# One comparison with row numbers in PSUM, where there were five with numbers in SBUF

**Profile.** One profiled execution on the slowest core, in us unless ns is written; L12 is line 12 of the kernel. 1 busy time (PEld: TensorE's weight loads), 2 busy tenths in 40 slices (PEclk: granted clock), 3 DMA queues, 4 the chain that ended last, 5 costly groups with the idle time before them and its releaser, 6 DMA issues.

```text
span 7131.1 us, 197658 instructions
## 1 busy us (share of the span) xinstructions
PE 7049.2 (99%) x61790; PEld 6531.2 (92%) x61790; DVE 6512.7 (91%) x11103; ACT 5356.6 (75%) x16509; POOL 5312.3 (74%) x5527
## 2 busy tenths in 40 slices
PE   7999999999999999999999999999999999999999
PEld 7999999999999799999999999979999999999997
DVE  8999999999999799999999999979999999999997
ACT  6777777777777577777777777757777777777775
POOL 6777777777777677777777777767777777777775
PEclk9999999999999999999999999999999999999999
DMA  2111111111111111111111111111111111111111
GB/s 67 33 32 32 32 33 32 32 32 33 32 32 32 28 32 32 32 32 32 32 33 32 32 32 32 33 27 32 32 32 32 32 32 32 32 32 33 32 32 30
DMA packets 620034, 232.59 MB, mean 33 GB/s; under 512 B 431106, under 2 KB 619055, under 8 KB 619732
## 3 DMA queue, kind: packets, MB, share of 16 engines
q1 hardware_dynamic: 444596, 186.77, 10.0%
q0 software_dynamic: 175392, 45.25, 8.4%
HBM read 225.53 MB, written 5.94 MB: 32 GB/s over the span
## 4 chain that ended last, share of the span: by engine, by line
POOL 28%; PE 27%; issue 17%; DVE 13%; DMA 11%; DVEq 2%; POOLq 0%; ACT 0%; SPq 0%; ACTq 0%
POOL zxs L438 28%; PE ps_p L531 22%; DMA zxs<-h_table,src_s 6%; DVE zxs L949 5%; DMA src_s<-in_src 4%; DVE picked L922 3%; PE ps_g L560 3%; DVE hots_a L863 2%; DVEq L970 2%; DVE zxs L945 1%; PE ps_g L578 1%; DVE x_all L989 1%; PE ps_p L633 0%; PE ps_p L635 0%; PE ps_g L576 0%
## 5 line engine op out<-in xcount | busy, mean ns | idle before, releaser
L438 POOL DMA_INDIRECT zxs<-h_table,src_s x5481 | 5255.6, 959 | 1738.5 <-issue 1602.6
L531 PE MATMUL ps_p<-h_split,hots_a 125*128 125x320 f32 x23490 | 3647.4, 312 | 19.6 <-DVE hots_a L863 9.5
L531 PEld LDWEIGHTS ps_p<-h_split,hots_a 125*128 125x128 f32 x23490 | 3461.4, 188 | 21.0 <-DVE hots_a L863 10.3
L680 ACT ACTIVATE hots_b<-code_s,rowpart_neg 125x256 fp32r<-125x256 f16 x3915 | 1651.9, 498 | 1580.1 <-PE ps_p L531 1562.6
L531 PE MATMUL ps_p<-h_split,hots_b 125*128 125x320 f32 x15660 | 2505.4, 314 | 0.0
L531 PEld LDWEIGHTS ps_p<-h_split,hots_b 125*128 125x128 f32 x15660 | 2299.0, 188 | 175.5 <-issue 175.5
L694 ACT ACTIVATE onehot<-iota,fact_s 128x32 f32<-128x32 f32 x9396 | 2066.2, 306 | 6.1 <-DMA fact_s<-x_all 6.1
L949 DVE TENSOR_TENSOR zxs<-ps_g,zxs 128x1536 f32<-128x1536 f32 x783 | 1376.3, 1758 | 296.7 <-DMA zxs<-h_table,src_s 245.6
L922 DVE TENSOR_TENSOR picked<-ps_p,masks 128x960 f32<-128x960 f32 (+1 forms) x1566 | 1544.2, 986 | 43.2 <-issue 12.7
L863 DVE TENSOR_SCALAR hots_a<-code_s,rowpart 125x384 fp32r<-125x384 f16 x3915 | 1418.6, 427 | 78.5 <-PE ps_p L531 57.6
L686 ACT ACTIVATE hots_b<-hots_b 125x1280 fp32r<-125x1280 f32 x783 | 998.1, 1275 | 24.9
(11 more groups left out here) (118 smaller groups left out, 912.6 us busy)
## 6 DMA issues: line engine op xcount, KB each, us to landing
code_s<-code_table SPq DMA_DIRECT2D x783, 156.2 KB
zxs<-h_table,src_s POOLq DMA_INDIRECT x5481, 2.3
attr_s<-in_edge_attr SPq DMA_DIRECT2D x783, 48.0 KB
src_s<-in_src SPq DMA_DIRECT2D x783, 6.0 KB
fact_s<-facts_table SPq DMA_DIRECT2D x780, 9.0 KB
facts_table<-x_all SPq DMA_DIRECT2D x1, 2349.0 KB, 7.8
g_sum<-in_dst SPq DMA_DIRECT2D x1, 1566.0 KB, 6.8
h_table<-zxs SPq DMA_DIRECT2D x12, 125.0 KB
```

Of the source, the lines that this page charges most:

```text
L438: pool.indirect_dma_start(out=to, out_offset=None, in_=h_table, in_offset=bass.IndirectOffsetOnAxis(ap=rows[:, t:t + 1], axis=0)).then_inc ...
L531: last = mm(ps_p[:, bank, 0:PART * D], hot[:, m, k * P:(k + 1) * P], h_split[:, h, m, :], start=(m == 0 and h == 0), stop=(m == PARTS - 1 ...
L680: last = nc.scalar.activation(hot_b[:, m, :], code_s[j][:, TRIPLE * P:], ACT.Abs, bias=rowpart_neg[0:ROWS, m:m + 1])
```

**Timings so far.**

- time, median of 3 runs: 7,132.88 us (7,131.98 to 7,135.2)
- profiled execution: 7,132.99 us, its span 7,131.1 us
- TensorE matmul, busy: 7,049.2 us (99%)
- TensorE weight load, busy: 6,531.2 us (92%)
- VectorE, busy: 6,512.7 us (91%)
- ScalarE, busy: 5,356.6 us (75%)
- GpSimd, busy: 5,312.3 us (74%)
- mean granted TensorE clock: 0.994

**Task.**

```python
def _nnconv(x, src, dst, edge_attr, ew, eb, rw, rb):
    W = (edge_attr @ ew + eb).reshape(edge_attr.shape[0], x.shape[1], rw.shape[1])
    xj = x[src]
    msg = jnp.einsum('ei,eio->eo', xj, W)
    agg = jax.ops.segment_sum(msg, dst, num_segments=x.shape[0])
    return agg + x @ rw + rb
...
h = jnp.maximum(_layernorm(x, axis=-1), 0.0)
for i in range(N_LAYERS - 1):
    h = _nnconv(h, src, dst, edge_attr, edge_w[i], edge_b[i], root_w[i], root_b[i])
    h = jax.nn.relu(_batchnorm(h, bn_gamma[i], bn_beta[i]))
h = jax.nn.relu(_nnconv(h, src, dst, edge_attr, edge_w[-1], ...))
out = x + h @ pred_w + pred_b
```

**Change tried.** The row numbers (one per row and part, 125 x 5) are copied once a layer into a free stretch of each of the three banks of `ps_g`. From then on one comparison makes all five parts of `hots_a`; it reads the numbers from PSUM, broadcast over the edges, and the codes from SBUF, broadcast over the parts. In the first round of a layer the chunks of the first two buffers keep the five comparisons. ScalarE's copy of the edge features waits for the comparison of its chunk.

```diff
+        PART_ROWS = slice(ATTR.stop, ATTR.stop + PARTS)
+        assert PART_ROWS.stop <= 512
...
+                    act.wait_ge(s_hot_a, c + 1 + done)
                     copy(ps_g[:, j, ATTR], attr_s[j][:].rearrange("p t f -> p (t f)")).then_inc(s_edge, 1)
...
-                for m in range(PARTS):
-                    last = v.tensor_scalar(hot_a[:, m, :], code_s[j][:, 0:TRIPLE * P], rowpart[0:ROWS, m:m + 1],
-                                           None, ALU.is_equal)
-                last.then_inc(s_hot_a, 1)
+                if isinstance(r, int) and r == 0 and j < SLOTS - 1:
+                    for m in range(PARTS):
+                        last = v.tensor_scalar(hot_a[:, m, :], code_s[j][:, 0:TRIPLE * P], rowpart[0:ROWS, m:m + 1],
+                                               None, ALU.is_equal)
+                    last.then_inc(s_hot_a, 1)
+                else:
+
+                    v.tensor_tensor(hot_a, code_s[j][:, 0:TRIPLE * P].unsqueeze(1).to_broadcast([ROWS, PARTS, TRIPLE * P]),
+                                    ps_g[0:ROWS, j, PART_ROWS].unsqueeze(2).to_broadcast([ROWS, PARTS, TRIPLE * P]),
+                                    ALU.is_equal).then_inc(s_hot_a, 1)
...
+                def numbers_step(j):
+
+                    if layer == 0:
+                        dve.wait_ge(s_turned, TURNS)
+                    v.tensor_copy(ps_g[0:ROWS, j, PART_ROWS], rowpart[0:ROWS, :]).then_inc(s_numbers, 1)
+                    dve.wait_ge(s_numbers, layer * SLOTS + (j + 1) % SLOTS + 1)
...
                     if later := ahead(r, j, last, 2):
+                        if first:
+                            numbers_step(later[1])
                         hot_a_step(*later, first and j + 2 < SLOTS, layer)
```

More of the change, by code:

```diff
@@ L180, in gnn @@
         ATTR = slice(ZW + 2 * CW, ZW + 2 * CW + TILES * FEAT)
-        assert ATTR.stop <= 512
+        PART_ROWS = slice(ATTR.stop, ATTR.stop + PARTS)
+        assert PART_ROWS.stop <= 512
         s_weights, s_x, s_dst, s_rowsrc = sem("s_weights"), sem("s_x"), sem("s_dst"), sem("s_rowsrc")
@@ L203, in gnn @@
         s_back, s_backed, s_pred, s_out = sem("s_back"), sem("s_backed"), sem("s_pred"), sem("s_out")
-        s_xadd, s_high = sem("s_xadd"), sem("s_high")
+        s_xadd, s_high, s_numbers = sem("s_xadd"), sem("s_high"), sem("s_numbers")
         s_zero, s_start, s_half = sem("s_zero"), sem("s_start"), sem("s_half")
```

**After the run.** New time over old: 1.0038, so close to no change.

| | before | after |
|---|---|---|
| time, median of 6 runs | 7,133.46 us (7,131.98 to 7,135.2) | 7,160.46 us (7,159.91 to 7,161.57) |
| span of the profiled execution | 7,131.1 us | 7,158.4 us |
| VectorE, busy | 6,512.7 us (91%) | 6,784.3 us (95%) |
| GpSimd, busy | 5,312.3 us | 5,243.1 us |

The ratio is 1.0038 (95% interval 1.0027 to 1.005): slower by 27 us. That is inside the stated range, and slower by more than 0.2%, which had been given a chance of 0.41 against 0.53 for a smaller difference.

What follows compares the result with a forecast made beforehand. The prediction took TensorE, without gaps at 8.81 us a chunk, to bound the kernel; VectorE's waits would absorb the longer comparison except about 10 us of stalls (261 rounds at 0.04 us), giving 7,142 us, 7,122 to 7,212 in 8 of 10 cases.

Steps and rivals of the forecast that it cites:

- TensorE is full, so the change can hardly make the kernel faster: Long middle of each layer: TensorE busy 999.95 us of every 1,000, none of its work removed; faster by over 0.2%: 0.06.
- The single comparison costs about 2.07 us to the next instruction, 0.39 more than the five: VectorE, each chunk: one comparison over 1,920 elements, estimated as 1.67 + 0.40 = 2.07 us, against 1.69 for five.
- The waits of VectorE's product for gathers, 94.3 us in 227 chunks or 0.42 us each, can take the added 0.39 us and leave 0.03: VectorE's product, each chunk: its 0.42 us wait for gathers can absorb the longer comparison's 0.39 us, with 0.03 us left over.
- Gathers are no longer held up and land earlier: GpSimd, gather beside the comparisons: may lose its 0.07 us hold-up (1.01 to 1.02 us instead of 0.95), helping absorb 0.39 us.
- the strongest way to a larger loss: Gathers stay late, one chunk in three stalls 0.25 us (0.39 less 0.14): 65 us, about 7,198 us; no separate chance given.
- A stall in the chunk after the three x additions, about 10 us: Chunk that also adds three x blocks, without a wait: a few hundredths of a microsecond a round; 261 rounds at 0.04 us.
- its rival: The strongest way to a larger loss: took 0.14 us, product's end to TensorE's sum, off 0.39, leaving 0.25 us a stall.

**Why the prediction was right in direction and too small.**

The main cause: VectorE became the engine that paces the rounds. The one comparison takes 2.06 us of it a chunk where the five took 1.69, and that fills the last of its waits, so that a round of three chunks lasts 26.56 us in all three layers, against 26.45 to 26.50 before and 26.41 us of TensorE's own work. Over the three layers this is 20.8 of the 27.3 us. One more comparison of 0.19 us a chunk on VectorE shows it: in the kernel after it cost 151 us (7,311.9 us), in the kernel before nothing (7,136.9 beside 7,138.6 us). With two of the three additions of the x part left out of each round, the kernel after fell to 7,120.0 us, 26.41 us a round, although the new comparison stayed.

- **TensorE is full, so the change can hardly make the kernel faster.** The kernel was not faster, but the reason was not the right one: TensorE's 999.95 busy microseconds of 1,000 did not set the pace of the kernel before. By the rows GpSimd's gathers did, though no run changed them alone. In 2,000 us none of the 1,587 pauses between them was longer than the 0.3 us that follow each, and 21 gathers with their pauses make 26.48 us a round, which is the round measured; TensorE's own work is 26.41. The prediction had the gathers' sum, 8.81 us a chunk, and called GpSimd nearly as full. The change does shorten the gathers, to 26.24 us a round. What that is worth where VectorE has room, the kernel without two of the three x additions shows: 7,120.0 beside 7,138.6 us.
- **The single comparison costs about 2.07 us to the next instruction, 0.39 more than the five.** The 2.07 is right: 2.06 to 2.07. The difference is a little too large: 2.07 less 1.69 is 0.38, and measured it is 0.37. The Trainium skill, page "VectorE: DVE Perf Modes", section on the TRN2 errata, gives (N + 151) / 0.96 ns for a tensor-tensor addition in fp32, an estimate of 2,157 ns for 1,920 elements; the trace has 2,154 for this comparison, with its second operand in PSUM.
- **The waits of VectorE's product for gathers, 94.3 us in 227 chunks or 0.42 us each, can take the added 0.39 us and leave 0.03.** This term was mis-sized, and it is the one that decided. A wait that ends with a gather also holds the 0.12 us that lie between the product (gathered rows times edge features) and VectorE's own reduction in front of it, and which stay when the gather comes early (27.9 us before 226 products after). There were 151 such waits in 227 chunks, so only (94.3 - 151 x 0.123) / 227 = 0.334 us a chunk was free. VectorE's busy time rose from 925.91 to 964.41 us of 1,000, that is from 24.53 to 25.61 us a round, by 1.08 us or 0.36 a chunk. 1.08 less 3 x 0.334 leaves 0.08 us a round over, not 0.09 to spare; measured, the second layer's round grew by 0.07 us. The window of the kernel before, 2600 to 3600 us, for this sum (busy us of PE, PEld, DVE, ACT, POOL):

```profile
2600.00:3600.00 1000.00, 999.92 (x8850) 935.81 (x8849) 925.91 (x1590) 768.46 (x2385) 758.25 (x794) 1.00 0.19 32
```

- **Gathers are no longer held up and land earlier.** Right: the mean gather went from 956 to 945 ns, and no product waits for one in the stretch. This is also why the strongest way to a larger loss, gathers that stay late and a stall of 65 us, did not come about.
- **A stall in the chunk after the three x additions, about 10 us.** The place was right. There TensorE starts its sum 4.71 us after it starts on `hots_a` (3,010.45 to 3,015.16 us); the other chunks take 4.57. These 0.14 us in each round are what 26.56 is longer than 26.41. But part of the stall was there before, 4.64 us:

```profile
3019.57 4.65 PE L531 MATMUL ps_p<-h_split,hots_a 125*128 125x320 f32 x30
...
3022.31 1.76 DVE L949 TENSOR_TENSOR zxs<-ps_g,zxs 128x1536 f32<-128x1536 f32 x1
...
3024.21 0.94 PE L560 MATMUL ps_g<-zxs,onehot 128*32 128x144 f32 x24
```

The prediction read the 0.14 us from the product's end (3,024.07) to the sum as nearly used-up room, and its rival took it off the stall. It was no room at all. It is the same 0.14 us in the kernel after (3,015.02 to 3,015.16), where TensorE is late for that product's sake in every round, so it is the time from one engine to the other.
- **ScalarE's new wait was not priced at all.** Once, in the first round of the first layer, it holds back a 9.3 us clearing and through it TensorE, which waits 4.83 us instead of 1.82 and then runs 30 products in 6.02 us instead of 4.64, part of them at a granted clock of 0.50. Up to the third product 5.2 us are lost. With the five comparisons back and the wait kept most of this loss stayed (26.9 us from the first product to the third, against 27.5 after and 22.3 before); with the wait and the copies gone it vanished (22.7).

Of the 27 us about 10 had been forecast, as a small stall beside a TensorE that sets the pace. That the measured time still lies in the range is owed to the width of the range, up to 7,212 us, and not to the sum that gave 7,142.

**What to carry to other kernels.**

Before a wait is counted as room for longer work, take off the part of it that the engine's own latency would fill anyway; here 0.12 us of each wait was not to be had, and instead of a spare 0.09 us a round there was a shortfall of 0.08. When two engines lie within 1% of each other, busy shares and the chain of waits do not say which one sets the pace (the chain of the kernel after names TensorE with 97%): add a known small operation to each kernel and see whether it is paid. An engine that looks idle can pace a kernel too: GpSimd was busy for 74% of the span before, and yet it was never held up, because the 0.3 us behind each gather do not count as busy. Look for the engine whose pauses are all its own. Fewer instructions are not less time: on VectorE five comparisons at 0.34 us each beat one at 2.06.

**What was not expected of the hardware.**

The place of the second operand costs nothing on VectorE and a great deal on GpSimd. The comparison took 2,154 ns with the row numbers in PSUM and in SBUF alike; but with both operands in SBUF, gathers that GpSimd issued beside it took 1.97 and 2.43 us instead of 0.94, and the kernel took 8,075.9 us where the kernel before took 7,126.2. The Trainium skill, page "SBUF — State Buffer", section "Who interferes with whom", says that a VectorE instruction with two inputs in SBUF contends with a GpSimd instruction that reads SBUF. The traces agree for a gather, which takes its row numbers from SBUF (`src_s`): its end lies 0.81 us behind the comparison's.

The five comparisons, with a number per row as their second operand, also hold up a gather beside them, but only from 0.95 to 1.01 us at 3,025.94 us. With the numbers in PSUM the gather that started under the comparison of 3,023.89 us, at 3,025.01 us, took 0.94.

The page of the kernel after names TensorE as the chain that ended last, by engine:

```profile
PE 97%; DVE 1%; issue 1%; DMA 0%; POOL 0%; DVEq 0%; ACT 0%; POOLq 0%; SPq 0%; ACTq 0%
```

That VectorE paces it shows in the regular distance of its products and in the experiments, not in this line.
